# Last layer of a graph attention network: running maxima and a register load placed elsewhere, row products dealt out anew

**Profiler page.** How to read it: one execution, slowest core, us unless ns; L and a number is a source line. 1 busy time by engine, 2 the same in 40 slices (tenths; PEclk the granted TensorE clock), 3 DMA queues, 4 the chain that set the end, 5 groups by cost and what they waited for, 6 DMA issues and landing times. The chain is left out here.

```text
span 2172.0 us, 42152 instructions
## 1 busy us (share of the span) xinstructions
PE 1645.1 (76%) x9238; PEld 1021.4 (47%) x9238; DVE 1666.6 (77%) x4640; ACT 1068.4 (49%) x3670; POOL 1548.2 (71%) x1716
## 2 busy tenths in 40 slices
PE   5378888878886557777777776578888888888873
PEld 4245454444443334444444443345555555555541
DVE  5678777777779746666666666769999999999988
ACT  2244444444342435545555444546666666666655
POOL 3577777777774577777777774767777777777763
PEclk8678878788877867888888778879999999999995
DMA  5665545455461244444444462144444444444421
GB/s 160 162 162 141 140 139 141 141 141 137 135 189 34 73 128 135 136 128 136 134 134 136 136 180 63 57 119 116 131 137 128 125 123 128 127 127 130 132 74 59
DMA packets 129625, 274.33 MB, mean 126 GB/s; under 512 B 39681, under 2 KB 64380, under 8 KB 129363
## 3 DMA queue, kind: packets, MB, share of 16 engines
q0 software_dynamic: 64704, 182.91, 31.1%
q1 hardware_dynamic: 60257, 85.13, 12.9%
q10 hardware_dynamic: 4427, 3.60, 0.6%
HBM read 255.34 MB, written 17.20 MB: 125 GB/s over the span
## 5 line engine op out<-in xcount | busy, mean ns | idle before, releaser
L1147 POOL DMA_INDIRECT rows<-table,index_all x1320 | 1280.4, 970 | 455.5 <-issue 354.5
L1549 PE MATMUL bank<-rows,onehot 128*128 128x264 f32 (+1 forms) x2640 | 958.9, 474 | 155.5 <-ACT rows L1309 83.9
L773 DVE TENSOR_TENSOR sums<-sums,bank 128x264 f32 (+1 forms) x1320 | 550.2, 417 | 211.3 <-PE bank L1549 128.3
L1549 PEld LDWEIGHTS bank<-rows,onehot 128*128 128x128 f32 x2640 | 488.4, 219 | 353.5 <-ACT rows L1309 133.2
L1309 ACT ACTIVATE rows<-rows,wgt 128x33 f32<-128x33 f32 (+2 forms) x1840 | 511.3, 358 | 0.1
L1261 ACT CAST onehot<-bank 128x768 f32<-128x768 bf16 x240 | 177.6, 742 | 220.4 <-PE bank L1472 220.2
L1317 ACT ACTIVATE prod<-bank 128x512 f32<-128x512 f32 x240 | 134.5, 561 | 197.0 <-PE bank L1561 190.8
L762 DVE TENSOR_TENSOR rows<-rows,wgt 128x260 f32<-128x260 f32 (+2 forms) x480 | 202.6, 422 | 0.7 <-ACT wgt L1302 0.7
L1568 PE MATMUL bank<-late,onehotT 128*128 x1320 | 191.3, 280 | 0.1
L1268 ACT COPY scoreT<-bank 44x256 f32<-44x256 f32 (+2 forms) x120 | 39.6, 330 | 264.3 <-PE bank L1502 216.4
L1472 PE MATMUL bank<-identb,onehotT 128*128 128x128 bf16 x1320 | 144.9, 259 | 28.7 <-DVE onehotT L654 24.1
(11 more groups left out here) (199 smaller groups left out, 1823.5 us busy)
## 6 DMA issues: line engine op xcount, KB each, us to landing
locb<-loc_d SPq DMA_DIRECT2D x120, 352.0 KB, 3.8
rows<-table,index_all POOLq DMA_INDIRECT x1320
flags<-flags_d SPq DMA_DIRECT2D x520, 27.5 KB
table<-rows SPq DMA_DIRECT2D x25, 136.0 KB, 1.7
table<-rows SPq DMA_DIRECT2D x25, 134.0 KB, 3.9
late<-table SPq DMA_DIRECT2D x1, 3300.0 KB, 15.2
table<-rows SPq DMA_DIRECT2D x25, 129.5 KB, 2.1
late<-table SPq DMA_DIRECT2D x1, 3212.5 KB, 15.8
```

The lines of the kernel that those rows point to most:

```text
L773: done(v.tensor_tensor(a, a, sum_bank(l, t, s)[:, 0:VV], ALU.add), "add")
L1147: g.indirect_dma_start(out=rows[:, t.u, s, 0:ROW[l]], out_offset=None, in_=table[l], in_offset=bass.IndirectOffsetOnAxis(ap=index_all[:, t ...
L1549: done(m.matmul(sum_bank(l, t, s)[:, 0:VV], onehot[:, t.u, s, :], rows[:, t.u, s, 0:VV], start=True, stop=True), "agg")
```

**Old kernel.**

- median of 3 runs: 2181.72 us (2175.05 to 2189.62)
- the profiled execution: 2173.77 us, span 2172.0 us
- VectorE busy: 1666.6 us, 77%
- TensorE matmul busy: 1645.1 us, 76%
- GpSimd busy: 1548.2 us, 71%
- ScalarE busy: 1068.4 us, 49%

**Reference program.**

```python
h = (x @ W.T).reshape(n, 8, 32)
h_src, h_dst = h[src], h[dst]
alpha = einsum('ehd,hd->eh', h_src, a_src) + einsum('ehd,hd->eh', h_dst, a_dst)
enc = relu(edge_attr @ edge_W.T + edge_b).reshape(-1, 8, 32)
alpha = alpha + sum(enc * h_dst, axis=-1)
alpha = where(alpha >= 0, alpha, 0.2 * alpha)
amax = segment_max(alpha, dst)
ex = exp(alpha - amax[dst])
denom = segment_sum(ex, dst)
attn = ex / maximum(denom[dst], 1e-10)
out = segment_sum(h_src * attn[..., None], dst) + bias     # then x = layernorm(x + out)
```

**Modification.** In the last layer only: the deal of row products goes from VectorE 0 1 3, ScalarE 2 5 8, GpSimd 4 6 7 9 10 to VectorE 1 2 4, ScalarE 0 3 6 8, GpSimd 5 7 9 10. The forward scan (`tops`) of batch t+2 goes from behind the edge dot product of slot 10 to the head of slot 10, and the backward scan (`tops2`) from the head of slot 0 of the next period to just behind the sum of slot 10. VectorE's register load of the next batch's block numbers goes from slot 4 to slot 7, behind that slot's edge dot product, and the destination one-hot (`hot`) from slot 6 to 7.

```diff
-OWNER = ("VAVVAVAVVVV", "VAAAAAAAAAA", "VVAVPAPPAPP")
+OWNER = ("VAVVAVAVVVV", "VAAAAAAAAAA", "AVVAVPAPAPP")
...
-    dict(tops2=0, links=2, finish=5, mask=10, scores=8, tops=10, hot=6, load=4,
+    dict(links=2, finish=5, mask=10, scores=8, tops=10, hot=7, load=7,
...
                     for s in range(B):
+                        if l == 2 and left > 2 and s == AT[l]["tops"]:
+                            tops(n2)
                         if left > 1:
-                            if s == AT[l]["tops2"]:
+                            if l < 2 and s == AT[l]["tops2"]:
                                 tops2(n1)
...
-                        if left > 1 and s == AT[l]["load"]:
-                            load(n1)
                         now = [(k, i) for p, k, i in plan if p + 1 == s]
                         for k, i in now:
                             dot(Batch(k // RING, k % RING), i)
+                        if left > 1 and s == AT[l]["load"]:
+                            load(n1)
                         if left > 2:
                             if s == AT[l]["scores"]:
                                 scores(n2)
-                            if s == AT[l]["tops"]:
+                            if l < 2 and s == AT[l]["tops"]:
                                 tops(n2)
                         add(t, s)
+                        if l == 2 and left > 2 and s == AT[l]["tops"]:
+                            tops2(n2)
...
                 tops(t1)
+                if l == 2:
+                    tops2(t1)
```

**After the run.** The kernel now needs 1.9% more time.

| | before | changed |
|---|---|---|
| median | 2178.62 us (2174.66 to 2189.62) | 2221.19 us (2216.24 to 2223.38) |
| ratio | | 1.0188, 95% interval 1.0169 to 1.0207 |
| profiled span | 2172.0 us | 2216.8 us |

The account below looks back on a forecast made before the run. It took VectorE to bound the kernel: 0.35 (load) + 0.2 (scan) - 0.2 (ScalarE) = 0.35 us a batch, 14 us over 40 batches, from 2181.72 to about 2168 us, 8 times in 10 between 2138 and 2194.

Parts of the forecast that it names:

- VectorE as what sets the pace: Last layer's batches: VectorE busy 603.71 of 660 us, every wait short, only 1.4 us idle a batch to win.
- slot 8's product come 1.1 us later: ScalarE, behind slot 6's added product of 1.80 us with about 0.7 us free; charged 0.2 us a batch.
- VectorE's backlog: Work VectorE still has queued, said to hide much of slot 8's 1.1 us delay, leaving a 0.2 us charge.
- the register load at slot 7: VectorE: load partly runs during the one-hot and dot product, saving 0.3 to 0.4 of a 0.71 us gap.
- the scan: Backward scan moved ahead: removes TensorE's wait of 1.1 us a batch, of which VectorE gains some 0.2 us.
- GpSimd wasn't the pace: GpSimd loses one row product; no gain was counted for it.
- The other side of the forecast: Late ScalarE products of slots 8 and 0 delay VectorE's sums 1.1 us a batch: 2204 us; over 1% slower, chance 0.14.

**Why the prediction was wrong.**

The main cause: slot 6's row product, moved from GpSimd to ScalarE, stood in ScalarE's program just behind the relu of slot 4's encoding. Its sum on TensorE stands ahead of the next encoding, and ScalarE's next relu waits for that one. So relu, product (1.80 us), sum (0.71 us) and encoding matmul became one chain, and the step between these two relus grew from 2.04 to 3.41 us, the mean over the steady periods. With this one product put one slot earlier, ahead of the relu and with the same four products on ScalarE, the kernel took 2167.63 us; the changed kernel took 2221.19 and the kernel before 2178.62.

- **The prediction took VectorE as what sets the pace, with only short waits.** Half right. VectorE was the busiest, 510.55 of 550 us in the steady part. But TensorE and ScalarE hand work to each other beside it, and 1.37 us more in one step of that exchange went to the period nearly whole (1.3 us): VectorE's busy time fell to 477.78 us. The Trainium skill, page "Perfetto Trace Analysis", section "Identifying the Most-Contended Engine", says to take the engine with the highest occupancy first. The busy times here agree that this was VectorE; they don't tell what a change on another engine costs.
- **It had slot 8's product come 1.1 us later, behind slot 6's on ScalarE, and charged 0.2 us a batch for it.** This is the step that failed, in place and in size. The prediction looked at what slot 6's product pushes back behind it on ScalarE, and not at who waits for that product. The step that holds slot 8's product kept its length, 3.41 us in both kernels; the one ahead of it, which holds slot 6's, grew by 1.37 us. With slot 8's product on GpSimd and slot 6's left on ScalarE the kernel still took 2221.6 us. In place of the 0.2 us charged, the new deal by itself, with scans and load left where they were, cost 35.3 us, 0.9 us a batch over 40 batches (1.1 us a period in the steady part).
- **It let VectorE's backlog hide much of the delay.** Not here. At slot 6 VectorE had no backlog left: in one steady period of the changed kernel its sum for slot 6, at 1785.91 us, had waited 0.41 us for TensorE, and its sum for slot 7 began after a gap of 0.93 us behind the register load.
- **It had the register load at slot 7 save 0.3 to 0.4 us, and the scan 0.2 us.** Right in direction under the old deal of products, too large in sum: with that deal kept and only the scans, the one-hot and the load moved, the kernel gained 8.2 us, 0.2 us a batch, where 0.55 was forecast; their shares were not measured apart. The gap at the load was 0.27 us there (9.0 us over 33). In the changed kernel it was 0.93 us (28.8 us over 31), and the moves gained nothing: 2221.19 us with them, 2216.1 us with the new deal alone. That the saving hangs on VectorE's backlog, which the new deal took away, fits these gaps. TensorE's wait for the scan fell from 36.0 to 14.1 us under the old deal and was gone with the new deal even where the scans hadn't moved.
- **It held that GpSimd wasn't the pace.** The runs bear this out: with a fifth product back on it (slot 6's) the changed kernel took 2167.49 us, and with four there and slot 6's product one slot earlier on ScalarE 2167.63 us.
- **The other side of the forecast** was the right kind of loss, late ScalarE products that hold up TensorE and VectorE's sums by 1.1 us a batch, 2204 us, but it named slots 8 and 0. Slot 0's product was late (TensorE waited 1.33 us for it), yet with the products of slots 0 and 2 exchanged between ScalarE and VectorE the kernel took 2221.86 us: the step from slot 9 to 0 got shorter by 1.15 us and the next one longer by 1.0. That way got a chance of 0.14 and an end of the range at 2194 us, both too small.

**What to carry to other kernels.**

Where two engines hand work back and forth, each in program order, ask of a moved step two things: what stands behind it on its new engine, and who waits for its result and what of its own engine waits for that in turn. A step ahead of a hand-over, in time in which the engine waits anyway, can be free (here 1.80 us of work in 1.79 us of idle time); the same step just behind it is added to the loop. The sum of a wait doesn't tell its worth: 76.7 us of TensorE's waits for ScalarE stand in the kernel with slot 6's product one slot earlier (2167.63 us), against 27.5 us in the slower kernel before (2178.62 us). And with the changed kernel's products of slots 0 and 2 exchanged between ScalarE and VectorE this wait fell from 101.5 to 57.8 us and the time stayed (2221.86 us).

The Trainium skill, page "Perfetto Trace Analysis", section "Optimization Strategy", says to find the gaps on the engine in question and what updates the semaphore each waits on, and to make that start sooner. The run with slot 6's product one slot earlier agrees, though the gap was on TensorE and not on the busiest engine: its whole edit was to start the producer of a 1.17 us gap one slot sooner, and it took 54 us less than the changed kernel.

**What the runs showed that had not been expected.**

- VectorE's register load of 11 numbers isn't a busy row. In the changed kernel's trace it stands on VectorE's queue with 1.29 us each (30 loads), and the engine shows it as idle time ahead of the next sum: 0.93 us on average there, 0.27 us under the old deal with the load at the same slot. In the kernel before, the trace put the 0.71 us gap down to TensorE, whose sum for that slot had ended at 1757.13 us, 0.78 us before VectorE began.
- One 128x264 product took 1.80 us on ScalarE as eight activations of 128x33 and about 0.60 us on GpSimd (four in 2.41 us in the changed kernel, five in 3.00 us before). The three times longer form was still the free one when it stood in the right gap.
- What one step of the period gained the next one lost to within 0.15 us, twice: 1.33 against 1.35 us with slot 8's product on GpSimd, 1.15 against 1.00 us with the products of slots 0 and 2 exchanged between ScalarE and VectorE.
